# v's weights in halves and a ring of 13 tiles of x in the first stage; norm of q and k, sines and output projection one unit later in the stream

## The chip, the cores and the metric

The kernel runs on all eight NeuronCores of one Trainium2 chip. Each core computes one batch element of 2048 rows by 1024 columns, and no core waits for another. The time is device microseconds of the slowest core. A core has TensorE (PE, matmuls into PSUM), VectorE (DVE), ScalarE (ACT), GpSimd (POOL) and SyncE (SP, which here only issues transfers); each runs its own list of instructions in order, and semaphores tie the lists together. Transfers issued from SP, ACT and POOL run on the same 16 DMA engines.

## The reference, cut to what matters

```
xn = layernorm(x)
s  = attention(xn): q, k, v = xn @ w_qkv; w = relu(q k^T / 8); w / (sum(w) + 1e-6); @ v; @ w_out;
     layernorm(xn + that) * gamma + beta          # 16 heads of 64
g  = silu(ffn(xn)), two layers of:
     h = shift_token(x);  q, k, v = h @ wqkv      # 8 heads of 64
     q = l2norm(q) * qs;  k = l2norm(k) * ks;  rotary_xpos(q, k)
     o = softmax attention over windows of 512, looking one window back
     x = x + o @ wo
     h = layernorm(shift_token(x)) * lg + lb;  a, g = h @ w1 + b1;  x = x + (a * gelu(g)) @ w2 + b2
out = x + s * g
```

## The kernel before

Rows are worked in 16 tiles of 128. There are five kinds of stage: the first stage (`p0_*`, norm of x and the product with v's weights), the projections to q and k (`p1_*`), the attention over all rows (`p2_*`), and for each of two layers a stream (`t_*`) and the wide product (`m_*`). The order on each engine is written out by hand, as lists of waits and instructions.

**First stage.** SP loads x tile by tile into `xr`, a ring of `XRING = 5` tiles (L320); from the sixth on it waits until the tile's old content is stored and cast. POOL issues the load of wv into `w0` (L327, one transfer that turns f32 into bf16), sets three constants, and issues wq into `w1` (L331); wk goes into `w0` after the last product with v's weights (L333). For tile t DVE takes the statistics (L379, L381), ACT makes the reciprocal root (L410, L412), DVE normalises in place (L385), ACT issues the store to `scr_xn` (L420) and casts to bf16 (L423), PE turns the eight blocks (L348, `turn`), DVE evicts them (L390, `evict`), PE multiplies with both halves of wv's columns (L361, 16 matmuls of 512 columns), and ACT evicts the result (`v_evict`, L436). PE turns two tiles ahead of the product. `wait_ge(s["wv_in"], 16)` stands ahead of the first product. DVE's order in the loop is statistics of t + 1, norm of t, eviction of t - 1.

**Stream.** A step `a` (-3 to 15) takes eight units, one for each head; units of steps 0 to 15 attend, and the other work of a tile is spread over the units of steps around it. In unit u PE turns the weights of head u (`weight_turn`, L1056), makes the scores of u + 2 but the last block (`scores`, L1014), multiplies the turned weights of u - 1 with v (`weigh`), does a piece of side work A, makes the last block of scores of u + 2 (`own_scores`), and does side work B. DVE evicts the turned weights (`evict`, L1120), does its own side work, and takes the maximum of the scores of u + 2 (`top`, L1127); ACT does its side work and then the exponentials of u + 2 (`weights`, L1246). So the side work of a unit stands between two links of the chain of heads on all three engines.

The side work that the change touches, for the queries and keys of tile a + 2: squares on ACT in unit 3, their sums on DVE in unit 4 (L1161), reciprocal roots on ACT in unit 5 (`r_norm`), the norm on DVE in unit 5 (`qk_norm`, L1169, which waits for `r_norm` and frees PSUM banks 0 and 1), the products with the sines on DVE in unit 6 (`sines`, L1180), then the rotation on POOL. The output projection of tile a - 1 (`out_project`, L971, two halves of four matmuls, into banks 0 and 1) is in slots 6B and 7B of PE, the turning of z of tile a + 3 in 6A, that of h of tile a - 3 in 7A. Steps 3 to 13 are full: five blocks of scores for each head, and all side work.

Of the kernel before, what the change touches and what calls it, by code (L numbers as in the profile page):

```python
# [6 lines left out]
F32 = mybir.dt.float32  # L7
# [23 lines left out]
XRING = 5  # L31
# [94 lines left out]
def host_layout(inputs):  # L126
# [44 lines left out]
    "x_in0", "x_in1", "x_in2", "x_in3", "x_in4", "x_var", "x_rstd", "x_norm", "xn_out0", "xn_out1", "xn_out2", "xn_out3", "xn_out4", "x_cast", "xT_mm", "xT_ev",  # L171
    "wv_in", "wq_in", "wk_in", "ones_set", "qkv_mm", "qkv_dve", "qkv_act",
# [22 lines left out]
def plan(nc):  # L195
# [39 lines left out]
    take("kTa", KT * S, BF16)  # L235
    take("va", NT * 8 * 192, BF16)
    take("w0", KT * D, BF16)
    take("w1", KT * D, BF16)
    take("xr", XRING * D, F32)
# [70 lines left out]

def p0_sync(e, k):
    s, dr, b = k.sem, k.dr, k.b
    xr = three(b["xr"], XRING)
    for t in range(NT):
        if t == 1:
            e.dma_start(b["ident"][:, :], dr["ident"]).then_inc(s["const_in"], 16)
# [3 lines left out]
        e.dma_start(xr[:, t % XRING, :], dr["x"][tile_rows(t), :]).then_inc(s[f"x_in{t % XRING}"], 16)  # L320


def p0_gpsimd(e, k):
# [3 lines left out]
    e.dma_start(w0[:, :, :], dr["wv_a"].rearrange("(k p) c -> p k c", p=128)).then_inc(s["wv_in"], 16)  # L327
    e.memset(b["eps"][:, 0:1], LN_EPS)
    e.memset(b["eps"][:, 1:2], 1e-6).then_inc(s["eps_set"], 1)
    e.memset(va[:, :, :, 64:128], 1.0).then_inc(s["ones_set"], 1)  # L330
    e.dma_start(w1[:, :, :], dr["wq_a"].rearrange("(k p) c -> p k c", p=128)).then_inc(s["wq_in"], 16)  # L331
# [4 lines left out]
def p0_tensor(e, k):  # L336
# [14 lines left out]
    e.wait_ge(s["const_in"], 16)  # L351
    turn(0)
    turn(1)
    e.wait_ge(s["wv_in"], 16)
    for t in range(NT):
        e.wait_ge(s["xT_ev"], t + 1)
        if t >= 3:
            e.wait_ge(s["qkv_act"], t - 2)
        for kk in range(KT):
            for nch in range(2):  # L360
                ins = e.matmul(bank(k, 2 * (t % 3) + nch), xT[:, kk, t * 128:(t + 1) * 128],  # L361
                               wv[:, kk, nch * 512:(nch + 1) * 512], start=(kk == 0), stop=(kk == KT - 1))
        ins.then_inc(s["qkv_mm"], 1)
        if t + 2 < NT:
            turn(t + 2)


def p0_vector(e, k):
    s, b = k.sem, k.b
    xr, xT = three(b["xr"], XRING), three(b["xnT"], KT)  # L370
# [3 lines left out]
    def stats(t):  # L374
# [3 lines left out]
        for j in range(2):  # L378
            e.bn_stats(bn[:, t % 2, j, :], xr[:, t % XRING, j * 512:(j + 1) * 512]).then_inc(s["x_var"], 1)  # L379
# [3 lines left out]
    def norm(t):  # L383
        e.wait_ge(s["x_rstd"], t + 1)
        e.tensor_scalar(xr[:, t % XRING, :], xr[:, t % XRING, :], mv[:, t, 0:1], rs[:, t:t + 1],  # L385
# [8 lines left out]
    for t in range(NT):  # L394
        if t + 1 < NT:
            stats(t + 1)
# [1441 lines left out]
```

## Time and profile before

| | us |
|---|---|
| three timed runs, lowest / median / highest | 2347.77 / 2688.68 / 2691.65 |
| the profiled execution | 2351.68 |
| its span, slowest core (the eight: 2332.9 to 2350.1) | 2350.1 |
| PE busy | 2120.3 (90%) |
| DVE busy | 1189.8 (51%) |
| ACT busy | 948.2 (40%) |
| POOL busy | 764.5 (33%) |

The profile is of one execution, on its slowest core. Busy shares are means over stages with different limits: a busy PE may be at half its clock, which the profile gives as granted clock. A row of the timeline has the start, the duration, the engine, the line, the operation, its output and inputs, and in brackets the idle time of the engine before it with what ended it. In the lines view the idle time stands behind the second bar.

### The profile page before, as it was taken

To read this page: it belongs to the slowest core of one execution; us is meant where nothing else is said; L and a number is where in the kernel's file an instruction comes from. 1 tells how busy PE (TensorE), PEld (TensorE's weight loads), DVE (VectorE), ACT (ScalarE), POOL (GpSimd) and SP (SyncE) were. 2 spreads that over 40 slices of the span, in tenths; PEclk is the share of its full clock that TensorE was granted. 3 is DMA by queue.
4 is the path that set the end of the run, shared out by engine and by line. 5 is a ranking of instruction groups with operands and counts; after the bars stand their busy time and mean duration, and the time that the engine had idled before them with its cause. 6 is when DMAs were issued, how large, how long until landed. Compare 5 with 4: busy or idle time off the path is not lost.

```text
span 2350.1 us, 38426 instructions; the slowest of 8 cores (2332.9 to 2350.1 us)
## 1 busy us (share of the span) xinstructions
PE 2120.3 (90%) x12720; PEld 1025.8 (44%) x12720; DVE 1189.8 (51%) x1690; ACT 948.2 (40%) x1625; POOL 764.5 (33%) x601
## 2 busy tenths in 40 slices
PE   4999999999977787879999999878788799999998
PEld 2444333333334555554444444334555544444443
DVE  3414887777766777762211121147777731111136
ACT  2413877777734556543110110045555431101121
POOL 1000135555546554433400301034445335003011
PEclk9999999999998888879999999988888799999999
DMA  9603401111063000024930445100000239504558
GB/s 221 174 1 80 91 10 37 38 44 38 28 169 113 15 11 15 12 50 85 158 57 3 79 74 123 32 4 13 14 12 14 50 64 152 87 1 65 79 152 300
DMA packets 53403, 162.32 MB, mean 69 GB/s; under 512 B 6016, under 2 KB 6784, under 8 KB 52704
## 3 DMA queue, kind: packets, MB, share of 16 engines
q0 software_dynamic: 30560, 90.19, 21.7%
q1 hardware_dynamic: 20352, 61.29, 8.1%
q10 hardware_dynamic: 2304, 8.39, 0.9%
q8 instruction: 112, 1.84, 0.3%
q14 instruction: 75, 0.61, 0.1%
HBM read 199.70 MB, written 25.17 MB: 96 GB/s over the span
## 4 chain that ended last, share of the span: by engine, by line
PE 81%; DVE 8%; issue 6%; ACT 2%; DMA 1%; DVEq 0%; ACTq 0%; POOLq 0%
PE psum L1624 25%; PE psum L1644 13%; PE psum L569 10%; PE psum L912 6%; PE psum L559 6%; PE psum L464 5%; PE psum L971 4%; PE psum L361 2%; PE psum L575 2%; PE psum L1056 2%; PE psum L1014 2%; DVE nm L1127 2%; DMA w<-wv_a 1%; DVE ss L1161 1%; DVE atT L1120 1%
## 5 line engine op out<-in xcount | busy, mean ns | idle before, releaser
L1624 PE MATMUL psum<-h2T,w1b 128*128 128x512 bf16 x2752 | 596.6, 379 | 3.7 <-DVE z L1763 3.1
L1624 PEld LDWEIGHTS psum<-h2T,w1b 128*128 128x128 bf16 x2752 | 268.5, 98 | 327.0 <-issue 5.6
L1696 ACT ACTIVATE gel<-psum,b1g 128x512 f32<-128x512 f32 (+1 forms) x176 | 111.4, 684 | 608.7 <-PE psum L1624 608.7
L626 DVE TENSOR_SCALAR wst<-psum 128x1024 bf16<-128x1024 f32 x256 | 312.0, 1222 | 63.5 <-PE psum L559 63.5
L696 ACT ACTIVATE wst<-psum 128x1024 bf16<-128x1024 f32 x256 | 261.7, 1023 | 106.2 <-PE psum L559 103.0
L1246 ACT ACTIVATE attn<-psum,nm 128x640 bf16<-128x640 f32 (+4 forms) x256 | 186.2, 727 | 248.1 <-DVE nm L1127 244.8
L1750 DVE SCALAR_TENSOR_TENSOR h4a<-psum,b1a,gel 128x512 bf16<-128x512 f32 x136 | 96.1, 747 | 362.1 <-ACT gel L1696 361.8
L569 PE MATMUL psum<-wst,va 128*128 128x512 bf16 x1024 | 270.7, 381 | 4.5 <-DVE wst L626 2.3
L1644 PE MATMUL psum<-w2b,h4a 128*128 128x512 bf16 x1088 | 240.3, 379 | 0.0
L1014 PE MATMUL psum<-kz,qr 128*128 128x128 bf16 (+1 forms) x752 | 163.1, 265 | 77.6 <-DVE atT L1120 77.3
L1500 POOL DMA_DIRECT2D w1b<-w_f x88 | 48.5, 552 | 535.4 <-PE psum L1624 530.7
L912 PE MATMUL psum<-wf,zT 128*128 128x512 bf16 x768 | 201.0, 397 | 13.8 <-ACT zT L1295 12.1
L1127 DVE TENSOR_REDUCE nm<-psum 128x1 f32<-128x640 f32 (+4 forms) x256 | 188.3, 736 | 46.5 <-PE psum L1018 45.7
L1056 PE MATMUL psum<-ident,attn 128*128 128x128 bf16 x1120 | 115.7, 235 | 66.6 <-ACT attn L1246 66.1
L559 PE MATMUL psum<-qTa,kTa 64*128 64x512 bf16 x1024 | 160.8, 382 | 5.2 <-ACT kTa L492 1.4
L1644 PEld LDWEIGHTS psum<-w2b,h4a 128*128 128x128 bf16 x1088 | 104.1, 98 | 133.7 <-issue 11.9
L1120 DVE COPY atT<-psum 128x640 bf16<-128x640 bf16 (+4 forms) x256 | 113.6, 444 | 85.6 <-PE psum L1056 75.9
L780 POOL TENSOR_TENSOR qTa<-us,den 64x512 bf16<-64x512 f32 x64 | 80.8, 1262 | 216.7 <-ACT den L716 208.9
L569 PEld LDWEIGHTS psum<-wst,va 128*128 128x128 bf16 x1024 | 90.4, 97 | 130.5 <-issue 87.7
L1763 DVE TENSOR_TENSOR z<-z,psum 128x1024 f32<-128x1024 f32 x32 | 39.1, 1221 | 208.3 <-PE psum L1644 208.3
L1056 PEld LDWEIGHTS psum<-ident,attn 128*128 128x128 bf16 x1120 | 85.4, 105 | 128.4 <-issue 103.9
L1365 POOL TENSOR_TENSOR qk<-qk,tc 128x512 f32<-128x512 f32 x64 | 81.5, 1293 | 174.2 <-DVE sq L1180 174.2
(119 smaller groups left out, 2744.0 us busy)
## 6 DMA issues: line engine op xcount, KB each, us to landing
w1b<-w_f POOLq DMA_DIRECT2D x84, 512.0 KB, 6.0
w2b<-w_f POOLq DMA_DIRECT2D x22, 512.0 KB, 9.2
xr<-x SPq DMA_DIRECT2D x16, 512.0 KB, 7.3
scr_xn<-xr ACTq DMA_DIRECT2D x16, 512.0 KB, 5.8
yx<-scr_xn SPq DMA_DIRECT2D x16, 512.0 KB, 3.6
scr_s<-yx SPq DMA_DIRECT2D x16, 512.0 KB, 2.7
z<-scr_xn SPq DMA_DIRECT2D x16, 512.0 KB, 7.3
xf<-x POOLq DMA_DIRECT2D x16, 512.0 KB, 6.1
```

The source lines that it names most:

```text
L559: e.matmul(bank(k, 2 * (r % 3) + j), kT[rows, hp, tile_rows(t)], qT[rows, hp, c * 512:(c + 1) * 512], start=True, stop=True, tile_position ...
L569: e.matmul(bank(k, 6 + j), va[:, t, g % 8, 64 * j:64 * j + 128], ws[:, i % 4, j * 512:(j + 1) * 512], start=(t == 0), stop=(t == 15)).then ...
L626: e.tensor_scalar(ws[:, i % 4, :], bank(k, 2 * (ring_item(i) % 3), 2), 0.0, None, ALU.max).then_inc(s["ev_dve"], 1)
L696: e.activation(ws[:, i % 4, :], bank(k, 2 * (ring_item(i) % 3), 2), AF.Relu).then_inc(s["ev_act"], 1)
L912: ins = e.matmul(out, zT[:, t % 2, kk, lo:lo + 128], wf[:, kk, j * 512:(j + 1) * 512], start=(kk == 0), stop=(kk == KT - 1))
L1014: return e.matmul(bank(k, score_bank(u), 2)[:, j * 128:(j + m) * 128], qr[:, a % 2, h // 2, :], kz[:, h % 2, h // 2, slot:slot + m, :], st ...
L1056: ins = e.transpose(turned(k, u)[:, tile_rows(j)], attn[:, u % 3, tile_rows(j)], ident)
L1120: e.tensor_copy(atT[:, u % 2, 0:w], turned(k, u)[:, 0:w]).then_inc(s["e_set"], 1)
L1127: e.tensor_reduce(nm[:, u % 4:u % 4 + 1], bank(k, score_bank(u), 2)[:, 0:w], axis=AX.X, op=ALU.max, negate=True).then_inc(s["m_set"], 1)
L1246: e.activation(attn[:, u % 3, 0:w], bank(k, score_bank(u), 2)[:, 0:w], AF.Exp, bias=nm[:, u % 4:u % 4 + 1], accum_out=sums[:, a % 2, h:h + ...
L1624: ins = e.matmul(pair[:, nch * 512:(nch + 1) * 512], w[:, kk, ag * 128:(ag + 1) * 128], h2T[:, kk, half * 1024 + nch * 512:half * 1024 + ( ...
L1644: ins = e.matmul(bank(k, pair + nch), h4_tile(b, kt)[0:rows, tile_rows(ti)], w2[0:rows, kt, nch * 512:(nch + 1) * 512], start=(kt == 0), s ...
```

## The change

It has two parts.

In the first stage wv is loaded in two transfers of 512 columns each, and wq waits for the second. PE makes the first half of the products of tiles 0 to 2 after the first transfer, turns tile 2 and 3 in between, waits for the second transfer, makes the second halves, and goes on with three tiles turned ahead. The ring of x has 13 tiles: five in `xr` and eight in `xr_k`, which lies where kTa is written in the next stage. SP holds tile 3 until tile 0 is there, tile 4 until tile 2, and tile 6 until the first half of wv. ACT issues the store of a tile five tiles late, and casts before it makes the next reciprocal root; DVE does norm of t, eviction of t - 1, statistics of t + 1. Before kTa is first written, DVE and ACT wait for the stores of the eight tiles (`k_free`).

In the stream DVE does `qk_norm` in unit 6 in place of 5 and `sines` in unit 7 in place of 6, ahead of the last norms of the attention stage that stand there in the first layer. PE does the first half of the output projection in slot 7A, behind the turning of h, in place of 6B.

```diff
-XRING = 5
+XRING = 13
+XR_OWN = 5
...
+    b["xr_k"] = nc.alloc_sbuf_tensor_at("xr_k", [128, (XRING - XR_OWN) * D], F32, offset=m.held["kTa"][0])[:, :]
...
-    take("xr", XRING * D, F32)
+    take("xr", XR_OWN * D, F32)
...
+def x_tile(b, t):
+
+    n = t % XRING
+    if n < XR_OWN:
+        return three(b["xr"], XR_OWN)[:, n, :]
+    return three(b["xr_k"], XRING - XR_OWN)[:, n - XR_OWN, :]
+
+
+def k_free(e, s):
+
+    for n in range(XR_OWN, XRING):
+        e.wait_ge(s[f"xn_out{n}"], 16)
...
 def p0_sync(e, k):
...
     for t in range(NT):
+        if t == 3:
+            e.wait_ge(s["x_in0"], 16)
+        elif t == 4:
+            e.wait_ge(s["x_in2"], 16)
+        elif t == 6:
+
+            e.wait_ge(s["wv_in0"], 16)
...
-    e.dma_start(w0[:, :, :], dr["wv_a"].rearrange("(k p) c -> p k c", p=128)).then_inc(s["wv_in"], 16)
+    for h in range(2):
+        cols = slice(h * 512, (h + 1) * 512)
+        e.dma_start(w0[:, :, cols], dr["wv_a"][:, cols].rearrange("(k p) c -> p k c", p=128)).then_inc(
+            s[f"wv_in{h}"], 16)
...
+    e.wait_ge(s["wv_in1"], 16)
     e.dma_start(w1[:, :, :], dr["wq_a"].rearrange("(k p) c -> p k c", p=128)).then_inc(s["wq_in"], 16)
...
+    def product(t, nch):
+        for kk in range(KT):
+            ins = e.matmul(bank(k, 2 * (t % 3) + nch), xT[:, kk, t * 128:(t + 1) * 128],
+                           wv[:, kk, nch * 512:(nch + 1) * 512], start=(kk == 0), stop=(kk == KT - 1))
+        return ins
+
     turn(0)
     turn(1)
-    e.wait_ge(s["wv_in"], 16)
+
+    e.wait_ge(s["wv_in0"], 16)
+    for t in range(3):
+        e.wait_ge(s["xT_ev"], t + 1)
+        product(t, 0)
+        if t:
+            turn(t + 1)
+    e.wait_ge(s["wv_in1"], 16)
     for t in range(NT):
-        e.wait_ge(s["xT_ev"], t + 1)
         if t >= 3:
+            e.wait_ge(s["xT_ev"], t + 1)
             e.wait_ge(s["qkv_act"], t - 2)
...
+            product(t, 0)
+        product(t, 1).then_inc(s["qkv_mm"], 1)
+        if t >= 1 and t + 3 < NT:
+            turn(t + 3)
...
     for t in range(NT):
-        if t + 1 < NT:
-            stats(t + 1)
         norm(t)
         if t >= 1:
             evict(t - 1)
+        if t + 1 < NT:
+            stats(t + 1)
...
     for t in range(NT):
+        e.wait_ge(s["x_norm"], t + 1)
+        if t >= 5:
+
+            store(t - 5)
+        if t >= 2:
+            e.wait_ge(s["xT_mm"], t - 1)
+        e.activation(xb[:, t % 2, :], x_tile(b, t), AF.Copy).then_inc(s["x_cast"], 1)
         if t + 1 < NT:
             rstd(t + 1)
...
+        if t >= 3:
+            v_evict(e, k, t - 3)
+    for t in range(NT - 5, NT):
+        store(t)
+    for t in range(NT - 3, NT):
+        v_evict(e, k, t)
...
+        if g == 32:
+            k_free(e, s)
...
+        if g == 33:
+            k_free(e, s)
...
-        elif slot in ("6B", "7B") and is_tile(a - 1):
-            out_project(a - 1, int(slot == "7B"))
-        elif slot == "7A" and is_tile(a - 3):
-            h_turn(a - 3)
+        elif slot == "7A":
+            if is_tile(a - 3):
+                h_turn(a - 3)
+            if is_tile(a - 1):
+                out_project(a - 1, 0)
+        elif slot == "7B" and is_tile(a - 1):
+            out_project(a - 1, 1)
...
-            elif h == 5 and is_tile(a + 2):
+            elif h == 6 and is_tile(a + 2):
                 qk_norm(a + 2)
-            elif h == 6 and is_tile(a + 2):
-                sines(a + 2)
-            elif h == 7 and l == 0 and -2 <= a <= 0:
-
-                if a == -2:
-                    y_stats(14)
-                    y_stats(15)
-                y_finish((12, 14, 15)[a + 2])
+            elif h == 7:
+                if is_tile(a + 2):
+                    sines(a + 2)
+                if l == 0 and -2 <= a <= 0:
+
+                    if a == -2:
+                        y_stats(14)
+                        y_stats(15)
+                    y_finish((12, 14, 15)[a + 2])
```

## Rows read from the trace of the kernel before

**Rows 1.** The page's first line.

```profile
span 2350.1 us, 38426 instructions; the slowest of 8 cores (2332.9 to 2350.1 us)
```

**Rows 2.** Chain of waits, first 160 us: start us, us, what.

```profile
1.57 34.20 DMA w<-wv_a
...
36.01 6.48 PE psum L361 x16
42.49 0.45 PE psum L348 x8
...
93.64 6.91 PE psum L361 x32
```

**Rows 3.** DMA queues, 6 to 36 us: packets, MB, share of 16 engines.

```profile
q0 software_dynamic: 1178, 2.38, 58.8%
q1 hardware_dynamic: 744, 2.72, 30.7%
```

**Rows 4.** Busy time: stretch us, PE, PEld, DVE, ACT, POOL, clock, DMA, GB/s.

```profile
70.00:80.00 10.00, 10.00 (x63) 5.08 (x61) 7.46 (x13) 6.75 (x12) 0.00 (x0) 1.00 0.68 220
```

**Rows 5.** Timeline, 20 to 22 us: start us, us, engine, line, operation.

```profile
20.46 0.21 DVE L381 BATCH_NORM_AGGREGATE xmv<-bn 128x2 f32<-128x12 f32 x1
...
21.16 0.20 ACT L412 ACTIVATE xrs<-xrs 128x1 f32<-128x1 f32 x1
```

**Rows 6.** DVE lines, 760.34 to 1011.98: count, busy us, mean ns, idle.

```profile
L1120 DVE COPY atT<-psum 128x640 bf16<-128x640 bf16 (+1 forms) x88 | 42.1, 478 | 22.6 <-PE psum L1056 22.6
...
L1169 DVE TENSOR_TENSOR qk<-psum,ss 128x1024 f32<-128x1024 f32 x11 | 13.5, 1225 | 13.7 <-ACT ss L1275 13.7
```

**Rows 7.** DVE lines, second layer, 1593.16 to 1844.54.

```profile
L1120 DVE COPY atT<-psum 128x640 bf16<-128x640 bf16 (+1 forms) x88 | 42.1, 478 | 22.0 <-PE psum L1056 21.2 <-PE psum L1068 0.7
```

**Rows 8.** Timeline, TensorE, units 6 and 7 of one step.

```profile
958.11 0.44 PE L1056 MATMUL psum<-ident,attn 128*128 128x128 bf16 x5 [0.47 <-ACT attn L1246]
...
958.80 0.61 PE L906 MATMUL psum<-ident,zb 128*128 128x128 bf16 x8
960.94 0.26 PE L1014 MATMUL psum<-kz,qr 128*128 128x128 bf16 x1 [1.53 <-DVE atT L1120]
...
961.17 1.87 PE L971 MATMUL psum<-wo,oT 128*128 128x512 bf16 x4
...
966.90 0.44 PE L1056 MATMUL psum<-ident,attn 128*128 128x128 bf16 x5
```

**Rows 9.** Timeline, VectorE, units 5 and 6 of that step.

```profile
956.75 0.47 DVE L1120 COPY atT<-psum 128x640 bf16<-128x640 bf16 x1
958.44 1.23 DVE L1169 TENSOR_TENSOR qk<-psum,ss 128x1024 f32<-128x1024 f32 x1 [1.22 <-ACT ss L1275]
959.58 0.81 DVE L1127 TENSOR_REDUCE nm<-psum 128x1 f32<-128x640 f32 x1
960.31 0.48 DVE L1120 COPY atT<-psum 128x640 bf16<-128x640 bf16 x1
960.71 1.42 DVE L1180 TENSOR_TENSOR sq<-qk,ts 128x256 f32<-128x256 f32 x4
```

**Rows 10.** Timeline, ScalarE, the same units.

```profile
956.97 0.80 ACT L1246 ACTIVATE attn<-psum,nm 128x640 bf16<-128x640 f32 x1 [0.20 <-DVE nm L1127]
...
960.55 0.80 ACT L1246 ACTIVATE attn<-psum,nm 128x640 bf16<-128x640 f32 x1 [2.28 <-DVE nm L1127]
...
961.39 1.02 ACT L1295 ACTIVATE zT<-psum 128x1024 bf16<-128x1024 bf16 x1
```

**Rows 11.** Busy time: that step's units 0 to 4, 6 and 7, and all.

```profile
943.25:955.46 12.21, 10.72 (x113) 6.84 (x112) 10.40 (x18) 6.86 (x16) 4.36 (x6) 1.00 0.05 16
...
958.11:966.90 8.79, 7.26 (x54) 4.59 (x55) 5.74 (x10) 4.31 (x9) 4.81 (x4) 0.61 0.01 4
sum 23.65, PE 19.11 PEld 12.27 DVE 17.80 ACT 13.52 POOL 11.83; mean PE 6.37 PEld 4.09 DVE 5.93 ACT 4.51 POOL 3.94
```

**Rows 12.** Busy time: units 6 and 7 of a second-layer step.

```profile
1791.84:1798.12 6.28, 4.71 (x54) 3.22 (x55) 5.42 (x10) 3.40 (x8) 2.52 (x3) 1.00 0.01 4
```

## What the change is predicted to do

> **What bounds the kernel now.** I read the page's first line, then the chain of waits over the first stage, the DMA queues of that stretch, the lines view of the stream stage, and last one step of the stream engine by engine. The profiled execution took 2351.68 us, 1.6 more than its span [rows 1]. Of the three timed runs the lowest is 2347.77 and the median 2688.68. The sum below is made against the profiled execution, which is 0.2% above the lowest run and 12.5% below the median, and the forecast is for executions of that kind.
>
> In the first stage TensorE is the bound from the moment v's weights are there: the chain is one transfer of 34.20 us, then 16 products, the first at 6.48 us and the others at half of 6.91, with 0.45 for each turning in between, until 100.55 [rows 2]. The first product took 16 matmuls at 0.405 us, the later ones 0.216: it ran at 1.2 GHz after an idle stretch, the rest at 2.4.
>
> In the stream stage no engine is full. Eleven full steps of the first layer (88 units, 760.34 to 1011.98) took 251.64 us, 22.88 each [rows 6], those of the second 251.38, 22.85 each [rows 7]. VectorE sits 13.7 us before L1169 (`qk_norm`) waiting for ScalarE, 1.25 per step [rows 6]. One step of 23.65 us shows how they hang together. `qk_norm` waits 1.22 us in unit 5; the maximum of unit 5 (959.58) and the eviction of unit 6 (960.31) stand behind it in VectorE's queue [rows 9]; so ScalarE idles 2.28 us before its exponentials [rows 10] and TensorE 1.53 us before the last scores of unit 6 [rows 8]. Then TensorE runs at half rate: the four output-projection matmuls at 961.17 take 1.87 us [rows 8], and the granted clock over units 6 and 7 is 0.61 [rows 11]. In another step it was 1.00 there, with the same order of work, and units 6 and 7 took 6.28 us [rows 12] in place of 8.79 [rows 11]. So the idle time costs twice: once itself, once by the clock, 2.51 us in this long step. This step is 0.77 longer than the mean 22.88, so I take 1.74 for the clock in a mean step.
>
> **The first stage.** Removed: the wait for the whole of wv before any product, q's weights from the contest, the early stores of xn. Added: wv in two halves, x up to 13 tiles ahead.
>
> When is the second half there? In the crowded stretch the 1178 weight packets took 58.8% of sixteen engines over 30 us, that is 15.3 us of all engines for 1024 packets (one matrix); x took 30.7% for 744 packets, 1.58 us for a tile of 128 [rows 3]. The halves double the packets at half the bytes: 15.3 if time goes by bytes, 30.7 if by packets. A weight packet reads 4 KB of f32, as an x packet does, and takes 0.24 us against 0.20; where equal bytes cost nearly the same I stay near the end by bytes and take 17. Ahead of the second half come six tiles of x by the new waits, and it shares the engines with the seven others: eleven tiles, 17.4 us, less a little since the first tiles of x travel before any weights. From the issue at 1.57 that gives 35, bounds 30 and 50. That is no earlier than the whole matrix came before (35.77).
>
> The Trainium skill (DMA: Bandwidth & Descriptors, "Queues, rings and completion order") says that a DMA engine takes turns between the queues that have work, packet by packet. By that rule the second half's 1024 packets meet all 896 packets of the seven tiles one for one, 13 tiles lie ahead of it, and the sum would be 3 us worse. No run here shows the rule at this packet size.
>
> What is gained is work done before that moment: three half products and four turnings. Behind it remain 13 products of 3.45, three halves of 1.73 and 12 turnings of 0.45: 55.4 us, against 64.5 before (36.01 to 100.55) [rows 2]. I add 1.5 because v's eviction of tile 0 now stands ahead of the cast of tile 4 in ScalarE's queue (bounds 0 and 3), and 1.5 because TensorE may have gone back to half rate (0, or 3.0 as in the first product). 35.2 + 58.4 is 93.6, a gain of 7 us; bounds: 12 gained, 8 lost.
>
> VectorE's new order puts the statistics of the next tile last, so `norm` waits for ScalarE each time: start of the aggregate to end of the exponential is 0.90 us [rows 5]. VectorE worked 7.46 of 10 us at TensorE's pace [rows 4], 2.9 of 3.9 per tile; with 0.8 waited it makes 3.7, still under 3.9. Without that margin each of 12 tiles would cost 0.1 or so. The waits `k_free` cost nothing: kTa is written half a projection stage after the last store that they name. wq waits on GpSimd until 35 and has until 93 for its 15.3 us; wk, behind it in that queue, waits for TensorE as before. On SP's queue only loads of x stand behind the three new waits.
>
> **The stream.** I walk units 5 to 7 of the step above, with hand-overs as the rows have them: eviction to scores 0.15 us (960.79 to 960.94) [rows 8, 9], start of the exponentials to the next turning 1.14 (956.97 to 958.11) [rows 8, 10].
>
> Unit 5: eviction done at 957.22 [rows 9], last scores 957.37 to 957.64, maximum from 957.74 to 958.55, where it started at 959.58 before. Exponentials from 958.7, turning of unit 7 at 959.85, where nothing else holds it.
>
> Unit 6: turning at 958.11 as before, z's turning until 959.41 [rows 8]; eviction from 958.75 to 959.23, scores at 959.4 where it was 960.94. `qk_norm` from 959.15, its reciprocal roots ready by 958.4, 1.14 until the next start [rows 9]; maximum 960.3 to 961.1, exponentials from 961.25, turning of the next step's unit 0 possible from 962.4.
>
> Unit 7: TensorE turns, scores and weighs from 959.85 to 960.55; h's turning waits for z's eviction, 1.02 us on ScalarE [rows 10] behind the exponentials of unit 7, until 960.85; then 0.61 as for z's turning, and four projection matmuls at 0.216, until 962.3; the last scores of unit 7, and four more: 963.25. So the next step starts 5.15 us after 958.11; it was 8.79, and 6.28 at full clock [rows 8, 11, 12]. `sines` ends at 962.9 and the maximum behind it at 963.6; the exponentials that need it are asked for 2.5 us after the step's start, so 1 us is left.
>
> A step is then 23.65 - 8.79 + 5.15 = 20.0 us at full clock. VectorE's 17.80 us of work [rows 11] fit in. But the idle time of units 4 and 5 ahead of 958.11 stays, so some falls of the clock stay; a fall that covers z's turning, unit 7's and h's costs up to 1. I take 20.5, bounds 20.0 and 21.74 (the clock as costly as now). The gain is 2.37 in each of 22 steps: 52 us. The three shorter steps at the head of each layer wait for `ss` too, between nothing and 1.25 each; I take 0.8, together 5. Before unit 0 VectorE does the same instructions in the same order, and in the last two steps half a projection moves between units with nothing in its way: zero, bounds 0.5 each way.
>
> Covers: GpSimd's rotation starts 0.6 us later and must be done by unit 4 of the next step; GpSimd is busy 11.83 of 23.65 us [rows 11]. Behind h's turning now stand half a projection and the last scores of unit 7: if GpSimd's h were late, they would wait too; the projection also waits for `qk_norm`, done by 960.4.
>
> Sum: 2351.68 - 7 - 52 - 5 = 2288.
>
> **Rivals.**
> A, as summed, 2272 to 2305 on its own: 0.50.
> B, the clock does not fall at all in full steps: 22 times 2.87 is 63, 2351.7 - 7 - 63 - 6 = 2276. For it: the 1.53 us stand directly before the fall. Against: 0.47 us and the idle time of unit 5 stay [rows 8]. 0.16.
> C, the clock costs as much as now: step 21.74, 22 times 1.14 is 25, with 3 for the short steps and 7: 2317. For it: what the clock fell after lies partly in unit 5, which keeps its idle time. 0.30.
> D, slower: the half rate spreads from units 6 and 7 into units 0 and 1, because the shorter step leaves the idle stretch of unit 5 nearer to them. There 16 products of 512 columns take 3.45 us at full rate and with the small ones some 4.5 more at half. The step would be 20.0 + 1.74 + 4.5 = 26.2, 3.4 over today's, 22 times 75, 2419. It decides when the clock costs more than 2.9 us per step, now 1.74. Against it: in the step shown the clock is 1.00 over units 0 to 4 [rows 11]. 0.04.
> That the halves bring the first stage nothing, or cost 8, shifts each case by 7 to 15 us and decides none.
>
> **Numbers.** Two percent, about what a measurement of this kernel tells from no change, is 47 us: the border is 2304.7. A lies nearly all below it, B all, C mostly above, D is slower: faster 0.62, same 0.34, slower 0.04. The range takes A and most of B and C: 2266 to 2322, with 0.06 left below and 0.14 above.
>
> **What would show it.** The first v product at 18 to 23 us and the second half's arrival near 35; the stage ends near 94. In the stream the wait of L1169 for `ss` near zero, ScalarE's 2.28 and TensorE's 1.53 us gone, the projection's eight matmuls together in unit 7, steps of 20 to 21 us, and a granted clock over units 6 and 7 well above 0.61. It is wrong if the last maximum of unit 7 starts unit 1 late, if h's turning waits for GpSimd, or if the clock in units 6 and 7 stays near 0.61.

## The result, and the profile after

The changed kernel takes 0.9778 of the time before (95% interval 0.9761 to 0.9795): 2294.40, 2295.44 and 2296.10 us against 2347.77 and 2349.86. Executions in which a whole die ran at a lower clock (they put the median of all four of the kernel before at 2519.27) are in no comparison here, while those in which two cores alone did stay in, which widens the intervals of e6, e8 and e11. The forecast was 2288.0, range 2266 to 2322. The measured time lies inside the range and inside case A's own, 7.4 us above the forecast in the profiled execution.

The page's first line of after; it answers to [rows 1]:

```profile
span 2293.9 us, 38250 instructions; the slowest of 8 cores (2283.1 to 2293.9 us)
```

The span lost 56.2 us. I cut both profiled cores at the same points of the program, the slowest core of before against the slowest of after:

| stretch | before us | after us | gain | forecast |
|---|---|---|---|---|
| first stage | 100.4 | 89.6 | 10.8 | 7 |
| attention stage and the stream's pre-steps | 495.2 | 498.1 | -2.9 | 0 |
| layer 1: steps 0 to 2 | 52.7 | 54.2 | -1.5 | 2.5 |
| layer 1: steps 3 to 13 | 251.6 | 225.4 | 26.2 | 26 |
| layer 1: last two steps and what drains | 39.3 | 41.5 | -2.2 | 0 |
| wide product and second layer's pre-steps | 489.0 | 490.1 | -1.1 | 0 |
| layer 2: steps 0 to 2 | 52.8 | 49.6 | 3.2 | 2.5 |
| layer 2: steps 3 to 13 | 251.4 | 222.7 | 28.7 | 26 |
| layer 2: last two steps to the end | 505.6 | 510.7 | -5.1 | 0 |

The products to q and k, between the first two rows, take 112.0 us in both kernels and are left out. The kernel's time is that of its slowest core; the median core gained less, 48.6 us (2337.9 to 2289.3), because the core that was slowest before had long steps in both layers.

First the first stage. Chain of waits of after, first 50 us (start us, us, what), answering to [rows 2]:

```profile
2.60 30.03 DMA w<-wv_a
32.63 0.35 issue
32.98 1.69 PE psum L384 x7
...
39.84 0.61 PE psum L378 x8
```

The same stretch as a timeline of TensorE (start us, us, engine, line, operation, in brackets the idle time before it and who ended it), up to the first matmul of the next stage:

```profile
21.34 6.05 PE L384 MATMUL psum<-w,xnT 128*128 128x512 bf16 x16 [4.87 <-DMA w<-wv_a]
...
32.98 3.40 PE L384 MATMUL psum<-w,xnT 128*128 128x512 bf16 x15 [1.87 <-DMA w<-wv_a]
36.87 0.61 PE L378 MATMUL psum<-ident,xb 128*128 128x128 bf16 x8 [0.48 <-ACT xb L466]
...
39.84 0.61 PE L378 MATMUL psum<-ident,xb 128*128 128x128 bf16 x8 [0.64 <-ACT xb L466]
...
89.65 1.67 PE L511 MATMUL psum<-xnT,w 128*128 128x512 bf16 x7
```

The first half lets TensorE start at 21.34, at half rate (16 matmuls in 6.05 us, where 15 take 3.40 later). The second half lands at 32.63. From 39.84 to the end of the stage this view shows no wait of TensorE.

Now the stream. Busy time of eleven full steps in each layer, and of units 6 and 7 in two steps (columns as in [rows 4]):

```profile
754.00:979.43 225.43, 187.08 (x1947) 128.15 (x1968) 194.86 (x341) 143.79 (x317) 126.90 (x109) 0.94 0.05 15
1560.57:1783.25 222.68, 184.82 (x1948) 126.74 (x1969) 193.94 (x342) 143.58 (x317) 117.41 (x87) 0.95 0.05 15
932.02:936.94 4.92, 4.61 (x53) 3.27 (x55) 4.77 (x10) 3.84 (x8) 0.48 (x2) 1.00 0.01 4
951.81:957.75 5.94, 5.72 (x56) 4.66 (x58) 4.87 (x10) 3.92 (x8) 0.97 (x2) 0.75 0.01 3
```

The same two rows for the kernel before, for the granted clock of the whole stretch:

```profile
760.34:1011.98 251.64, 202.37 (x1968) 132.52 (x1969) 194.29 (x341) 144.00 (x317) 127.76 (x109) 0.87 0.04 13
1593.16:1844.54 251.38, 203.01 (x1968) 132.54 (x1969) 194.41 (x341) 143.79 (x317) 119.62 (x89) 0.88 0.04 13
```

VectorE's work is the same 194 us; the step became shorter by the waits and by the clock, 0.87 to 0.94. Units 6 and 7, which were 8.79 us at 0.61 [rows 11] and 6.28 at 1.00 [rows 12], now take 4.92 at 1.00 and 5.94 at 0.75. A full step in which the clock does not fall took 21.1 us and takes 19.77: of the 2.4 and 2.6 us gained per step 1.4 are the waits, and the rest is the clock.

How often the clock falls can be counted. Steps 4 to 13 of both layers on eight cores are 160 steps, and units 6 and 7 had a granted clock of 1.00 in 26 of them before and in 67 after. So more than half of the steps still have a fall in them: eleven steps at 19.77 would be 217.5. The same count is given for several experiments below.

VectorE's line of `qk_norm` over the first layer's eleven steps (count, busy us, mean ns, idle before), answering to [rows 6]:

```profile
L1223 DVE TENSOR_TENSOR qk<-psum,ss 128x1024 f32<-128x1024 f32 x11 | 13.4, 1215 | 0.0
```

The 13.7 us that `qk_norm` waited for `ss` are gone.

### The profile page after: what moved, and what is told of

It reads as the page before. It is cut to its first block, busy times and chain, and to the rows that moved or that the text cites. A ratio compares the mean times of both kernels' runs of the same rounds, so it can differ in the third digit from the quotient of the medians.

```text
span 2293.9 us, 38250 instructions; the slowest of 8 cores (2283.1 to 2293.9 us)
## 1 busy us (share of the span) xinstructions
PE 2078.8 (91%) x12514; PEld 1017.3 (44%) x12720; DVE 1190.5 (52%) x1690; ACT 946.7 (41%) x1625; POOL 767.1 (33%) x602
## 4 chain that ended last, share of the span: by engine, by line
PE 78%; DVE 9%; issue 6%; DMA 4%; ACT 3%; DVEq 0%; POOL 0%; ACTq 0%; POOLq 0%; SPq 0%
PE psum L1679 26%; PE psum L620 10%; PE psum L1699 10%; PE psum L963 6%; PE psum L610 6%; PE psum L511 5%; PE psum L1022 2%; PE psum L1110 2%; PE psum L626 2%; PE psum L384 2%; PE psum L1068 2%; DMA sf<-scr_s 2%; DVE nm L1181 2%; DVE ss L1215 1%; DMA w<-wv_a 1%
```

## The experiments

Each is timed beside the kernel before on the same chip, but not beside the changed kernel, so a difference of a few microseconds from that one is weak unless a stretch of the trace shows it; stretches are read from the trace as in the table above. Where a time is given as a median over cores, it is that of the profiled execution.

**One part at a time.** The change is two changes: the first stage, and the stream. e1 keeps the old stream, e2 the old first stage.

```diff
 e1: the functions of the first stage as changed, side() and VectorE's units 5 to 7 as before
 e2: the functions of the first stage as before, side() and VectorE's units 5 to 7 as changed
```

> Only the first stage is changed; the stream has its old order. Theory (the two parts add up, each where it stands): the first stage ends near 89 us in place of 100.5, and all that follows is shifted by that: 2338 to 2342, ratio to before 0.995. Full steps of the stream stay at 22 to 23.7 us on the slowest core. Rival (what is gained at the head is given back later, since the first kernel's later stages lost some microseconds against before): 2350, ratio 1.000.

> Only the order of the stream is changed; the first stage is as before. Theory: 22 full steps of 20.2 to 20.6 us in place of 22.9, first stage to 100.5: 2303 to 2308, ratio 0.982. Rival (the step's gain depends on what the first stage shifts, by the phase of the clock): steps of 21.5 and more, 2325, ratio 0.99.

Measured: e1 1.0011 (0.9994 to 1.0028), the number of its rival, and e2 0.983 (0.980 to 0.986; 2304.3 to 2306.3 us), as its theory had it. In e1 the first stage ended at 89.5 in place of 100.6 (medians of the cores), and nothing of these 11 us reached the end of the slowest core (3 us reached that of the median core). e1's slowest core, eleven full steps in each layer, and under it the second layer of its fastest core:

```profile
752.60:1007.40 254.80, 204.12 (x1969) 133.48 (x1970) 195.28 (x341) 144.39 (x318) 128.45 (x109) 0.87 0.04 13
1589.20:1844.00 254.80, 205.59 (x1968) 133.74 (x1969) 194.37 (x341) 143.73 (x318) 119.55 (x89) 0.87 0.04 13
...
1582.40:1820.10 237.70, 192.03 (x1969) 126.96 (x1970) 193.87 (x341) 143.20 (x318) 119.20 (x89) 0.93 0.04 14
```

The same instructions take 254.8 us on one core and 237.7 on another, at a granted clock of 0.87 and 0.93. Before, the cores were spread in the same way, 237.8 to 252.2 in the first layer and 237.7 to 251.4 in the second; in e1 all eight were at 251.5 to 255.0 in the first. So in the old order a step's length depends on how often the clock falls, and the slowest core sets the time. Whether the clock is what gave the 11 us back is what e9 and e10, below, try.

**The two halves of the stream's change.** e3 puts the first half of the projection back to unit 6; e4 leaves the projection in unit 7 and puts `qk_norm` back to unit 5 and `sines` to unit 6. Both have the new first stage.

```diff
 e3
-        elif slot == "7A":
-            if is_tile(a - 3):
-                h_turn(a - 3)
-            if is_tile(a - 1):
-                out_project(a - 1, 0)
-        elif slot == "7B" and is_tile(a - 1):
-            out_project(a - 1, 1)
+        elif slot in ("6B", "7B") and is_tile(a - 1):
+            out_project(a - 1, int(slot == "7B"))
+        elif slot == "7A" and is_tile(a - 3):
+            h_turn(a - 3)
 e4
-            elif h == 6 and is_tile(a + 2):
+            elif h == 5 and is_tile(a + 2):
                 qk_norm(a + 2)
...
+            elif h == 6 and is_tile(a + 2):
+                sines(a + 2)
```

> The changed kernel with the first half of the output projection back in slot 6B; norm and sines stay in units 6 and 7. Theory: the projection's first half now waits for the norm (it frees its banks) and holds unit 7 up: turning of unit 7 near 3.2 us after that of unit 6 in place of 1.75, the rest of the step 0.6 shorter; a full step 20.4 at full clock, 21 to 21.5 with falls: 2305 to 2318. Rival A (moving the projection out of the half-rate stretch is what gained): the step is back at 22 to 23, 2335 to 2345. Rival B (the projection's place does not matter): 2296.

> The changed kernel with norm of q and k back in unit 5 and sines in unit 6; the projection's halves stay in slots 7A and 7B. Theory: VectorE waits 1.2 us for ScalarE before the norm again, TensorE 1.5 us before the last scores of unit 6, and the clock falls as before; only unit 7's turning comes about 1 us earlier: a full step 21 at full clock, 21.8 to 22.5 with falls: 2322 to 2335. Rival A (the projection's place is what gained): 2296 to 2300. Rival B (nothing is left of the stream's gain): 2340.

Measured: e3 0.9831 (0.980 to 0.986; 2304.6 and 2306.6), at the lower edge of what was expected: where the clock does not fall (114 of 160 steps) units 6 and 7 take 5.47 us and a step 20.57; the last two steps take 38.1. e4 1.0155 (1.013 to 1.018; 2378.9 to 2384.9): slower than before by 1.6%, and some 50 us above what I expected. Its units 6 and 7, on TensorE:

```profile
820.87 0.61 PE L957 MATMUL psum<-ident,zb 128*128 128x128 bf16 x8
823.01 0.27 PE L1068 MATMUL psum<-kz,qr 128*128 128x128 bf16 x1 [1.53 <-DVE atT L1174]
...
825.05 1.04 PE L1040 MATMUL psum<-ident,h2b 128*128 128x128 bf16 x8
825.89 1.91 PE L1022 MATMUL psum<-wo,oT 128*128 128x512 bf16 x4
...
827.81 1.56 PE L1022 MATMUL psum<-wo,oT 128*128 128x512 bf16 x4
```

The wait of 1.53 us is still there, as in [rows 8], but the projection that came after it is now in unit 7; behind the wait the clock falls in every step (1.00 in units 6 and 7 in none of the 160 steps; in a full step 0.62 there and 1.00 over units 0 to 5), and h's turning (1.04 in place of 0.61) and most of the projection run at half rate. A full step is 23.9. The kernel is slower, as rival D of the prediction had it, but not by that rival's mechanism: units 0 and 1, into which the half rate was to spread, stay at 1.00. e4 and e1 differ in the projection's place alone, so in this kernel moving TensorE's work away from behind an idle stretch made the fall dearer; by what way is not shown. Against e1 (2349.9, median of its runs), which shares the first stage, the norm alone is worth 44 us (e3), the projection alone costs 32 (e4), and with the norm moved the projection gives 10 more.

**What is left in a full step.** e5 gives TensorE work to do in the idle time of unit 5, which the change left.

```diff
+        if slot in ("5A", "5B") and is_tile(a) and is_tile(a + 3):
+            if slot == "5A":
+                e.wait_ge(s["qt_ev"], T0 + a + 2)
+            for _ in range(2):
+                e.matmul(bank(k, 2), ident, wf[:, 0, 0:512], start=True, stop=True)
```

> The changed kernel with four more matmuls of 512 columns in unit 5 of every full step, put into the unread turning bank at a point where TensorE has idle time; nothing is left out, the results of the four are thrown away. Theory (what is left of a full step over 19.8 us comes from falls of TensorE's granted clock after the idle time of units 4 and 5): the clock stays at 1.00 through units 6 and 7 in more steps than now, full steps come to 19.8 to 20.1 us on all cores (now 20.2 to 20.5 in the mean), which is 6 to 14 us in 22 steps, 2282 to 2290, ratio to before 0.972 to 0.976. Rival (unit 5 has no room: the four matmuls of about 0.22 us each stand in TensorE's queue ahead of unit 6): steps of 20.5 to 21.2, 2300 to 2312, ratio 0.980 to 0.985.

Measured: 0.9719 (0.960 to 0.984), 2278.7 to 2280.9 us, lower than the theory's 2282 to 2290 and 13 us or more below the three times of the changed kernel. Eleven full steps in each layer:

```profile
751.36:970.44 219.08, 186.53 (x1977) 123.61 (x2008) 194.10 (x342) 143.28 (x317) 125.95 (x108) 0.99 0.05 15
1547.28:1764.36 217.08, 185.43 (x1978) 122.19 (x2009) 193.34 (x344) 143.43 (x317) 117.66 (x87) 1.00 0.05 15
```

219.1 and 217.1 in place of 225.4 and 222.7, at a granted clock of 0.99 and 1.00. Work that computes nothing made the kernel faster: units 6 and 7 keep 1.00 in 153 of 160 steps (67 in the changed kernel), while a step without a fall is no shorter than there (19.8). So the clock in units 6 and 7 hangs on the idle time of the units before. The full steps give 12 us; another 3.4 stand in the second layer's steps 0 to 2, which the fill covers too (46.2 in place of 49.6, medians). The Trainium skill (TensorE: Matmul & The Clock Gate, "HAM oscillation — how this bites in real kernels") says that a loop with a DMA wait in every round can start each round's matmuls at half rate, and that restructuring the loop or giving TensorE more work per round helps. e5 agrees for waits on other engines, with a granted clock of 0.99 over the steps of the first layer; e4 shows that another order can also make it worse, 0.62 over units 6 and 7.

**The old order, filled.** If the clock is what swallowed e1's 11 us, holding it up in the old order must bring them back.

```diff
 e9: the kernel before, and e10: e1, each with e5's lines and
         elif slot == "6A" and is_tile(a + 3):
+            if is_tile(a):
+                for _ in range(4):
+                    e.matmul(bank(k, 2), ident, wf[:, 0, 0:512], start=True, stop=True)
             z_turn(a + 3)
```

> The kernel before with extra matmuls of 512 columns whose results nobody reads, in TensorE's idle time of every full step: four in unit 5 and four in unit 6 ahead of z's turning; nothing is left out. Theory (the old order runs at 21.6 or at 22.9 us per step, and the only difference is whether TensorE's granted clock falls in units 6 and 7): full steps come to 21.2 to 21.8 on every core, eleven of them to 234 to 240 us in both layers where they were 237 to 252; time 2322 to 2335, ratio 0.990 to 0.995. Rival (the two patterns have another cause, as GpSimd's or ScalarE's order): eleven steps stay spread from 237 to 252, time as before.

> The same fill of TensorE's idle time in the old stream order, with the changed first stage. Without the fill the new first stage gave nothing in the old order (1.0011). Theory (its 11 us were given back because the cores entered the stream in the pattern of the lower clock): with the clock held up, eleven steps take the same as in the run with the old first stage, and this kernel ends 9 to 13 us before that one, 2310 to 2324, ratio 0.985 to 0.990. Rival (the gain of the first stage is taken by a wait behind it, whatever the clock): this kernel and the filled one with the old first stage end within 3 us of each other.

Measured: e9 0.9886 (0.986 to 0.991; 2314.9 to 2317.5), e10 0.9863 (0.983 to 0.990; 2310.6 to 2311.3). Eleven steps of the first layer, e9 on two cores, 0 and 2, which took 252.2 and 237.8 in the profiled execution of the kernel before:

```profile
763.40:996.50 233.10, 196.24 (x2016) 127.27 (x2049) 193.25 (x341) 142.17 (x317) 127.86 (x109) 0.99 0.04 14
760.20:993.10 232.90, 199.67 (x2048) 127.16 (x2049) 193.25 (x341) 141.98 (x317) 127.54 (x109) 0.99 0.04 14
```

and one core of e10:

```profile
750.40:985.90 235.50, 201.31 (x2049) 127.96 (x2050) 194.42 (x341) 143.07 (x318) 127.65 (x109) 0.98 0.04 14
```

With the clock held up (1.00 in units 6 and 7 in 143 and 144 of 160 steps) the spread of the cores is gone in the first layer (232.4 to 233.2 in e9), and e9 is faster than its theory had it. The new first stage now gives 6.2 us (2317.4 to 2311.2) where it gave none, which lies between the two expectations. In medians over cores the first stage ends 10.3 earlier, but 1.3 go back in the attention stage and pre-steps and 2.3 in the full steps of the first layer. Most of that is in step 3, whose heads have four blocks (the five that are given for steps 3 to 13 above hold from step 4 on): it takes 22.4 to 22.5 us on four cores of e10 and 20.8 to 21.1 on the others, against 19.6 in e9 (20.2 on one core). Unit 6 of step 3, e10 and then e9:

```profile
765.27:770.78 5.51, 5.51 (x29) 3.20 (x30) 4.32 (x8) 2.35 (x6) 1.54 (x2) 0.51 0.02 6
```

```profile
778.06:781.78 3.72, 3.18 (x35) 2.10 (x34) 3.72 (x9) 1.77 (x5) 0.75 (x1) 1.00 0.04 11
```

There the fill did not hold the clock. So more than half of what e1 lost came back with the clock in the full steps, and of the rest a part went to the clock in step 3. Why the clock falls in step 3 behind the new first stage, and why e1's cores all fell into the pattern of 0.87 in the first layer, is not settled.

**The first stage.** e6 holds x's tiles from 6 on until the second half of wv is there; e7 lets TensorE wait for both halves.

```diff
 e6 (p0_sync)
-            e.wait_ge(s["wv_in0"], 16)
+            e.wait_ge(s["wv_in1"], 16)
 e7 (p0_tensor)
-    e.wait_ge(s["wv_in0"], 16)
+    e.wait_ge(s["wv_in1"], 16)
     for t in range(3):
```

> The changed kernel with the loads of x from tile 6 on held until the second half of wv is there, where now they are held until the first half is. Theory (the second half comes at 32.6 us because the seven tiles of x share the DMA engines with it): it lands at 27 to 29, the idle time before the next product goes, and the first stage ends 3 to 5 us earlier, at 84 to 87 us; the whole kernel 0 to 5 us shorter. Rival (the tiles of x then come too late for the turnings that fill the gap): the second half lands earlier but TensorE waits for x instead, the first stage ends at 89 to 92.

> The changed kernel where TensorE waits for both halves of wv before its first product, so that the three half products and the turnings between are no longer done early. Theory (what the first stage gains is the work done before the second half is there, three halves of 1.7 us and turnings of 0.45): the first stage ends 4 to 6 us later than now, at 93 to 96 us. Rival (the gain comes from the earlier arrival of x and wq, and TensorE is not the bound behind the second half): it ends at 89 to 91.

Measured: the first product that needs the second half in e6, and then the first product of all in e7, on TensorE:

```profile
29.98 3.62 PE L384 MATMUL psum<-w,xnT 128*128 128x512 bf16 x16
34.08 0.61 PE L378 MATMUL psum<-ident,xb 128*128 128x128 bf16 x8 [0.48 <-ACT xb L466]
```

```profile
33.03 5.90 PE L384 MATMUL psum<-w,xnT 128*128 128x512 bf16 x16 [16.57 <-DMA w<-wv_a]
```

In e6 the second half lands at 26.9 to 27.9 over the cores, where it was 30.1 to 34.7, as expected, and the wait for it is gone. But the stage ends at 87.5, not at 84 to 87, against 89.1 (medians): TensorE was already busy with halves until 29.98, and what the weights held up is now held up by the casts of tiles 4 and 5 on ScalarE. The times of the whole, 2291.6, 2295.8 and 2323.5, don't tell it from the changed kernel (ratio 0.982, 0.961 to 1.003). In e7 the stage ends at 97.3, 8 us later than the change's and more than the 4 to 6 expected; the slow first product, 2.5 us longer than a later one, now stands behind the weights too, which about makes up the difference; the kernel took 2305.2 in its one run.

**The last steps.** In the changed kernel the last two steps of a layer became slower. e8 puts the first half of the projection back to unit 6 there alone.

```diff
+        elif slot == "6B" and is_tile(a - 1) and not is_tile(a + 2):
+            out_project(a - 1, 0)
         elif slot == "7A":
             if is_tile(a - 3):
                 h_turn(a - 3)
-            if is_tile(a - 1):
+            if is_tile(a - 1) and is_tile(a + 2):
                 out_project(a - 1, 0)
```

> The changed kernel where, in the steps that have no q and k left to norm (a + 2 is no tile), the first half of the output projection goes back to unit 6; all full steps are as changed. Theory (the last two steps became slower because unit 7 now holds both halves while unit 6 stands nearly empty and the clock falls): steps 14 and 15 with the tail take 38 to 39.5 us in each layer in place of 41.1, together 3 to 6 us, 2290 to 2293, ratio to before 0.975 to 0.9765. Rival (the last steps are set by VectorE and ScalarE, and the projection's place does nothing): 40.7 to 41.3, same time as the changed kernel.

The last two steps of the first layer with what drains, the changed kernel first, then e8:

```profile
979.43:1020.90 41.47, 28.57 (x288) 21.68 (x289) 26.89 (x47) 18.73 (x41) 14.60 (x13) 0.75 0.30 66
```

```profile
975.90:1015.20 39.30, 28.08 (x290) 20.37 (x289) 26.99 (x47) 18.45 (x41) 14.63 (x13) 0.78 0.33 69
```

The medians over cores go from 41.1 to 39.0 us in the first layer and, up to the first matmul of the wide product, from 40.6 to 38.0 in the second. The whole kernel took 2291.8, 2292.6 and 2323.7; its ratio (0.9817, 0.960 to 1.004) is too wide to show a gain of that size, the stretches show it.

**Together.** e11 has e5's fill (in the last steps too), e6 and e8; e12 adds small matmuls ahead of the first product.

```diff
 e12 (p0_tensor)
     turn(1)
+    e.wait_ge(s["xT_ev"], 1)
+    for n in range(32):
+        e.matmul(bank(k, 1)[:, 0:128], ident, xT[:, n % KT, 0:128], start=True, stop=True)
     e.wait_ge(s["wv_in0"], 16)
```

> The changed kernel with three things together: the fill of TensorE's idle time in unit 5 (now in the last steps too), x from tile 6 on held until the second half of wv is there, and the first half of the output projection back in unit 6 in the last two steps of each layer. Theory (the three gains stand in different stages and add up: about 15 us, 1 to 2 us, and 2 us in each layer): 2272 to 2278, ratio 0.968 to 0.972. Rival (they touch the same idle time, or the fill in the last steps delays what sets the end there): 2279 to 2284, no better than the fill alone.

> The previous combination (fill, hold, last steps) with 32 more matmuls of 128 columns after the second turning, into a bank that nobody reads, while TensorE waits for the first half of wv; nothing is left out. Now the first product's 16 matmuls take 5.9 us (at half rate, after 3.7 us of idle time) where later ones take 3.4. Theory (the half rate follows from the idle time ahead of it, and TensorE is the bound from there on): the 16 matmuls take 3.4 to 3.6 us, the first stage ends 2 to 2.6 us earlier than in the run before, at 84.5 to 86, and the kernel comes to 2266 to 2269. Rival (ScalarE's casts of tiles 4 and 5 and the second half of wv bound the next products, so the time appears as idle time before them): the first product is as short, but the stage ends at 86.5 to 88.5 and the kernel stays at 2269 to 2271.

e11 took 2269.9, 2270.5, 2295.1 and 2300.5 us (ratio 0.9746, 0.970 to 0.980). In the third, which was profiled, two cores took 127.4 us for the products to q and k in place of 112.0 and set the time. e12, which has all of e11 in it, took 2270.7 to 2271.9, 0.9667 (0.962 to 0.971): 24 us below the changed kernel. So the three gains add up, as the theory of e11 had it, and this is a version that beats both kernels; in both, units 6 and 7 are at 1.00 in all 160 steps. The fourth idea gained nothing. e12's head on TensorE:

```profile
16.26 2.84 PE L392 MATMUL psum<-xnT,ident 128*128 128x128 bf16 x32
21.40 0.50 PE L384 MATMUL psum<-w,xnT 128*128 128x512 bf16 x1 [2.31 <-DMA w<-wv_a]
22.12 4.58 PE L384 MATMUL psum<-w,xnT 128*128 128x512 bf16 x14 [0.22 <-issue]
```

The 32 small matmuls were through after 2.84 us, 2.31 idle remained, and the product still ran mostly at half rate (0.33 us a matmul): the granted clock is 1.00 from 16.26 to 21.40 and 0.68 from there to 26.70. The stage ended at 88.1 as in e11 (88.0; medians). Neither expectation was tested, since both have the first product short and it was not; whether a fast first product would help is open.

## Why the prediction was right or wrong

**The mechanism of the stream: right.** `qk_norm`'s wait went to nothing, ScalarE's 2.28 and TensorE's 1.53 us in unit 6 went with it, and the eight matmuls of the projection stand in unit 7. One step of after, TensorE, VectorE and ScalarE:

```profile
932.02 0.44 PE L1110 MATMUL psum<-ident,attn 128*128 128x128 bf16 x5 [0.47 <-ACT attn L1301]
...
933.77 0.44 PE L1110 MATMUL psum<-ident,attn 128*128 128x128 bf16 x5 [0.22 <-ACT attn L1301]
...
936.94 0.44 PE L1110 MATMUL psum<-ident,attn 128*128 128x128 bf16 x5
```

```profile
932.64 0.49 DVE L1174 COPY atT<-psum 128x640 bf16<-128x640 bf16 x1 [0.15 <-PE psum L1110]
933.04 1.22 DVE L1223 TENSOR_TENSOR qk<-psum,ss 128x1024 f32<-128x1024 f32 x1
934.17 0.81 DVE L1181 TENSOR_REDUCE nm<-psum 128x1 f32<-128x640 f32 x1
```

```profile
935.14 0.80 ACT L1301 ACTIVATE attn<-psum,nm 128x640 bf16<-128x640 f32 x1 [0.63 <-DVE nm L1181]
```

The walk in the prediction put unit 7's turning 1.74 us after unit 6's and the next step 5.15 after it; the rows give 1.75 and 4.92. The eviction, `qk_norm` and the maximum of unit 6 follow each other 0.62, 1.02 and 2.15 us after the turning, the exponentials 3.12; the walk had 0.64, 1.04, 2.19 and 3.14. A full step at full clock is 19.77, forecast 20.0.

**The clock: right in the mean.** The walk allowed 0.5 us a step for falls, because the idle time of unit 5 stays. The mean steps are 20.49 and 20.24 against 20.5, and e5 shows the reason: with that idle time filled, 19.9 and 19.7. A fall costs about 1 us (20.80 against 19.77), as the prediction had it. Rival B (no fall, 2276) is near the changed kernel with the fill (2280), not the changed kernel; rival C (the clock as dear as now, 2317) did not come. Rival D's mechanism came in no run: e4 was slower by falls in units 6 and 7 alone.

**The first stage: right in direction, a third too small.** Gain 10.8, forecast 7, bounds 12. The mis-sized term is the second half's arrival: 32.6 (30.1 to 34.7 on the eight cores) against 35. It costs what stands in its way: with x held back it took 27 (e6), so the seven tiles of x do delay it by some 5 us. The sum by the Trainium skill's rule of turns (DMA: Bandwidth & Descriptors, "Queues, rings and completion order"), 38, was further off; whether the turns or the time of a packet differ from what I took, no run here tells apart. Of the other two terms one came and one did not. v's eviction did delay the casts, 0.48 and 0.64 us of idle time against 1.5 taken. The 1.5 taken for the half rate behind the second half's arrival were nothing: TensorE was at half rate in the first product (6.05 us), ahead of that arrival, where it had to wait anyway, and behind it 15 matmuls take 3.40. With 32.63, 55.4 for what remained, 1.1 for the casts and 0.35 of issue the stage would end at 89.5; it ended at 89.65. VectorE's wait for ScalarE came as worked out, 0.79 us a tile against 0.8:

```profile
41.01 0.81 DVE L425 TENSOR_SCALAR xr_k<-xr_k,xmv,xrs 128x1024 f32<-128x1024 f32 x1 [0.79 <-ACT xrs L452]
```

**What was put at zero: the step that failed.** The prediction put everything outside the first stage, the full steps and the three short steps of each layer at zero. The stretches at zero lost 11.3 us and the short steps 3.3 of their 5; the first stage and the full steps gave 6.7 of it back, and the rest is the miss. The cause is shown for the last two steps of each layer, 2.2 and 2.0 us, and open for most of the others.

The last two steps: "half a projection moves between units with nothing in its way: zero, bounds 0.5 each way". They took 2.2 us more in the first layer and 2.0 more in the second (39.3 to 41.3, up to the first matmul of the wide product), and e8 gives this back in both by undoing the move there. I had asked what stands in the way of the moved matmuls and not what they leave behind: in these steps no `qk_norm` comes, and unit 6 is left nearly empty. The last step of the first layer on TensorE, before:

```profile
1047.13 0.69 PE L1056 MATMUL psum<-ident,attn 128*128 128x128 bf16 x5
...
1047.90 1.46 PE L971 MATMUL psum<-wo,oT 128*128 128x512 bf16 x4
1049.41 0.44 PE L1056 MATMUL psum<-ident,attn 128*128 128x128 bf16 x5
...
1051.29 3.62 PE L1624 MATMUL psum<-h2T,w1b 128*128 128x512 bf16 x16
```

and after:

```profile
1014.53 0.69 PE L1110 MATMUL psum<-ident,attn 128*128 128x128 bf16 x5
...
1016.87 0.69 PE L1110 MATMUL psum<-ident,attn 128*128 128x128 bf16 x5 [1.39 <-ACT attn L1301]
...
1020.90 3.62 PE L1679 MATMUL psum<-h2T,w1b 128*128 128x512 bf16 x16
```

Before, the four matmuls of the projection stand between the turnings of units 6 and 7, and unit 7's turning waits for nothing. After, TensorE is idle there for 1.39 us, and the four come behind unit 7's turning instead. From unit 6's turning to the wide product it is 4.16 us before and 6.37 after. On all eight cores and in both layers this idle time is 1.1 to 1.4 us after, 0 to 0.6 before and 0 to 0.5 in e8. So the half projection had nothing in its way, but it had filled a wait. The mean granted clock of the last two steps with what drains is 0.74 before and 0.75 after, so a lower clock is not the cause.

The short steps: 5 us of gain forecast, 1.7 came (-1.5 and 3.2; in medians over cores 0.1 and 3.2). The wait of `qk_norm` for `ss` is gone as forecast, 3.3 us in each layer before and 0.0 after, but in the first layer the clock fell more. Steps 0 to 2 of each layer, before and after:

```profile
707.63:760.34 52.71, 40.54 (x303) 23.05 (x304) 33.36 (x76) 27.50 (x78) 29.78 (x23) 0.84 0.40 124
1540.32:1593.16 52.84, 40.07 (x303) 23.12 (x304) 29.95 (x74) 27.68 (x78) 18.47 (x14) 0.84 0.02 6
```

```profile
699.82:754.00 54.18, 41.22 (x298) 24.53 (x304) 33.43 (x76) 27.14 (x78) 29.03 (x22) 0.79 0.37 121
1510.98:1560.57 49.59, 38.07 (x298) 23.29 (x304) 29.14 (x74) 27.41 (x77) 16.83 (x13) 0.86 0.02 7
```

Why it fell more there was not tried.

The attention stage and the pre-steps: 2.9 us on the profiled core, 1.3 in the medians, and 1.3 to 1.7 in every kernel with the new first stage whatever the stream, against 0.2 and 0.0 in the two with the old one (e2, e9). It comes with the new first stage; what brings it about wasn't tried. Nor was it for the 1.1 us of the wide product.

The end of the second layer, 5.1 us on the slowest core: 2.0 of it are the last two steps, as above, and 3.0 stand in the drain, from the start of the last matmul (11.7 against 8.7 us; the median core 9.9 against 8.7). The drain differs from core to core in both kernels, and its cause was not tried.

**The whole.** e1 shows that the sum's first term was no term in the old order: 11 us of first stage changed nothing in the slowest core's time there. In the new order e2 and the changed kernel differ by 9 us (2304.7 to 2295.4), so it does count. The sum had added two terms that depend on each other; it came out near because the new order of the stream let the first one through. That it missed by 7.4 us and not by more is in part luck: the gains of the first stage and the full steps were forecast 6.7 us too small, and those of all other stretches together 14.6 too large.

## What to carry to other kernels

Price TensorE's idle time twice, once as itself and once by the clock in the stretch behind it, and ask of every matmul that is moved what it leaves empty. Where a chain of short waits can't be closed, matmuls that nobody reads, put into the idle time, can be worth some 15 us beside the moves, as here. And before a gain in an early stage is added to a sum, see whether the cores differ in a later stage at the same work: then the slowest core's clock decides what of it arrives.

## What the runs showed of the hardware that was not expected

- Eight cores with the same program and the same work differ by 14 us in eleven steps (237.8 to 252.2), at granted clocks of 0.92 and 0.87; eight unread matmuls a step bring all to 232.4 to 233.2.
- Moving four matmuls of the projection from right behind an idle stretch of 1.53 us into the next unit, with that stretch left in, made steps of 23.9 us at a mean granted clock of 0.62 over units 6 and 7.
- Four unread matmuls of 512 columns a step, in the idle time of unit 5, took the steps whose units 6 and 7 keep a clock of 1.00 from 67 to 153 of 160.
- 32 small matmuls that ended 2.31 us ahead of a product did not keep that product at full rate.
